# Input rows of a sample kept together in DRAM, in place of one unbroken piece per load

### Which function is being tuned?

```python
xt = jnp.transpose(x, (0, 2, 1))
had = jnp.einsum('bhd,bmd->bhmd', xt, xt)     # (B, 64, 32, 64)
had = had.reshape(B, F, D, D)                 # F = 32, D = 64
iu, ju = jnp.triu_indices(D, k=1)
V = had[:, :, iu, ju]                         # (B, 32, 2016)
return V.reshape(B, -1)
```

### Which lines change?

The input in DRAM is no longer rearranged by load. It lies tile by tile, sample by sample, with the 32 rows of a sample together. A load still brings the same rows to the same place in SBUF, but its source now has one part per partition at a distance of `X` = 2048 float32, 8 KB; before, the parts of 1, 2 or 4 KB followed each other without a gap. The loads, their order, engines and waits, the multiplications and the stores are as they were; the rearrangement on the host is outside the measured time.

```diff
         def load(engine, n):
             t, j0, j1 = LOADS[n]
-            rows = bass.AP(x_dram.tensor, (t * X + j0 * ROW) * P, [[(j1 - j0) * ROW, P], [1, (j1 - j0) * ROW]])
+            rows = bass.AP(x_dram.tensor, t * P * X + j0 * ROW, [[X, P], [1, (j1 - j0) * ROW]])
             engine.dma_start(x[:, t * X + j0 * ROW:t * X + j1 * ROW], rows).then_inc(rows_loaded[n], 16)
...
-    x_pieces = np.empty((CORES, TILES * P * X), x.dtype)
-    for t, j0, j1 in LOADS:
-        at = (t * X + j0 * ROW) * P
-        x_pieces[:, at:at + (j1 - j0) * ROW * P] = x[:, t, :, j0:j1].reshape(CORES, -1)
+    x_pieces = np.ascontiguousarray(x).reshape(CORES, TILES * P * X)
```

### Where does the old version spend its time?

How to read it: one execution, slowest core, us unless ns; L and a number is a source line. 1 busy time by engine, 2 the same in 40 slices (tenths; PEclk the granted TensorE clock), 3 DMA queues, 4 the chain that set the end, 5 groups by cost and what they waited for, 6 DMA issues and landing times.

```text
span 197.8 us, 231 instructions; the slowest of 8 cores (196.5 to 197.8 us)
## 1 busy us (share of the span) xinstructions
DVE 145.0 (73%) x127; POOL 0.2 (0%) x4
## 2 busy tenths in 40 slices
DVE  2999999999999999999999999999694000000000
POOL 0000000000000000000000000000000000000000
DMA  6999999999999999999999999999999999999996
GB/s 95 318 398 378 348 350 359 348 353 358 361 358 356 354 335 356 346 347 358 357 352 358 343 356 351 344 353 345 356 354 355 342 369 348 350 359 351 334 367 263
DMA packets 9650, 68.18 MB, mean 345 GB/s; under 512 B 1072, under 2 KB 1328, under 8 KB 4656
## 3 DMA queue, kind: packets, MB, share of 16 engines
q1 hardware_dynamic: 8784, 66.46, 95.9%
q10 hardware_dynamic: 864, 1.70, 2.8%
HBM read 2.10 MB, written 66.06 MB: 344 GB/s over the span
## 4 chain that ended last, share of the span: by engine, by line
DMA 42%; DVE 33%; issue 0%; SPq 0%; DVEq 0%
DMA unit_dram<-products 41%; DVE products L161 33%; DMA x<-x_dram 1%; SPq L201 0%; SPq L200 0%; DVEq L171 0%
## 5 line engine op out<-in xcount | busy, mean ns | idle before, releaser
L161 DVE TENSOR_TENSOR products<-x 128x256 f32<-128x256 f32 (+4 forms) x127 | 145.0, 1224 | 5.5 <-DMA x<-x_dram 3.6
L243 POOL MEMSET const-uint8-127<- 128x1 uint8 x1 | 0.1, 102 | 0.0
L243 POOL MEMSET const-bfloat16-1.0<- 128x1 bf16 x1 | 0.1, 101 | 0.0
L243 POOL MEMSET const-float32-0.0<- 128x1 f32 x1 | 0.1, 98 | 0.2 <-issue 0.2
L243 POOL MEMSET const-float32-1.0<- 128x1 f32 x1 | 0.1, 98 | 0.0
## 6 DMA issues: line engine op xcount, KB each, us to landing
unit_dram<-products SPq DMA_DIRECT2D x10, 1312.0 KB, 7.7
unit_dram<-products SPq DMA_DIRECT2D x9, 1344.0 KB, 7.6
unit_dram<-products SPq DMA_DIRECT2D x8, 1376.0 KB, 8.1
unit_dram<-products SPq DMA_DIRECT2D x14, 512.0 KB, 9.8
unit_dram<-products SPq DMA_DIRECT2D x6, 1024.0 KB, 15.1
unit_dram<-products SPq DMA_DIRECT2D x2, 2048.0 KB, 19.4
unit_dram<-products SPq DMA_DIRECT2D x4, 992.0 KB, 5.5
unit_dram<-products SPq DMA_DIRECT2D x1, 3200.0 KB, 22.2
```

The source lines that it names most:

```text
L161: return nc.vector.tensor_tensor(out, in0, in1, MULT)
L243: nc = bacc.Bacc("TRN2", target_bir_lowering=False, num_devices=CORES)
```

### How fast was the old version?

| | |
|---|---|
| time, median of 3 runs | 199.4 us (199.16 to 199.7) |
| time of the profiled execution | 199.18 us |
| its span, slowest core (all cores) | 197.8 us (196.5 to 197.8) |
| VectorE busy | 145.0 us (73%), 127 instructions |
| DMA | 9650 packets, 68.18 MB, mean 345 GB/s |
| one load of 128 KB, issue to landing | 2.9 us (SyncE), 3.1 us (ScalarE) |
| four loads of 256 KB on ScalarE's queue, median | 7.3 us |

### What was predicted before the run?

The prediction took the DMA engines as the bound. Load cost within some 3% (up to 0.2 us) and a first landing moved by at most 0.1 us gave 199.4 us, no change, range 198.8 to 200.5 us.

### Faster or slower?

Change in run time: +1.1%.

The changed kernel took 201.66 us (median of 4 runs, 201.29 to 201.87) against 199.54 us before: a ratio of 1.0109, 95% interval 1.0089 to 1.0129. It is slower by 2.1 us.

A forecast was written before the change was run, and what follows sets the result against it.

The forecast's parts named there:

- bound by the DMA engines: Whole kernel: DMA engines busy nine tenths or more in every slice but the first and last; 66.06 of 68 MB are stores.
- The packets stayed as they were: ScalarE's queue: 864 packets for six loads expected to stay, of 1, 2 and 4 KB, only read from new places.
- the two places where the change could act: First load, 2.87 us of waits before the first product, and engine time load packets take from stores, 6.8 us in all.
- The rival that it gave, load packets a fifth longer: All loads: scattered reads lengthen packets a fifth, losing 1.4 us, 200.8 us; chance of slower by over 0.3% was 0.17.
- the price of a read at the new place: All loads: reads 8 KB apart expected to cost within some 3% of what they cost now, up to 0.2 us.
- the first landing to move by 0.1 us at most: Start of the kernel: landing of the first load, VectorE's only wait for a load, expected to move at most 0.1 us.

### Why was the prediction wrong?

The main cause of the 2.1 us: with the rows of a sample together, one load reads its pieces at a distance of exactly 8 KB, and in these runs, in which all eight cores load at once, a part of the reads at that distance is slow. It costs in two places, both in the first 20 us. The first load, which VectorE needs before it can do anything, lands 3.1 to 5.2 us after its issue in place of 2.5 to 3.4, and the stores, which fill the DMA engines to the end, begin late with it. And the four later loads hold the DMA engines longer while stores want them: their packets take 59 to 72 us in sum in place of 43 to 47. With these four in unbroken pieces and only the earlier loads at 8 KB it was 47 to 63 us, so their own distance is a part of that, not all. That the distance is the cause is shown by samples 9 KB apart, equally scattered: 1.0013 times the time before (1.0000 to 1.0026), where 8 KB took 1.0109 and in a second measurement 1.0126. That the lateness of the first load counts is shown by putting it alone, 128 KB of 2 MB, back into an unbroken piece: 1.0029 (1.0002 to 1.0056). Which place is the larger is not shown. Single cores lost some 2 us by either one alone: 200.0 us with a late start and 367 GB/s from 10 to 20 us, 199.8 us with an early start and 333 GB/s there, where the slowest core before took 197.8 us and moved 386 GB/s.

What held. The kernel is bound by the DMA engines: from 20 us on it moves 352 GB/s in both forms, and the end moved with the bytes that were missing by 20 us. The packets stayed as they were, 864 on ScalarE's queue and 9650 in all. The prediction named the two places where the change could act, the first load and the engine time of load packets, and both were hit. The rival that it gave, load packets a fifth longer, came out in size on the slowest core: ScalarE's queue took 2.8% of 197.8 us of the engines (5.5 us) before and 3.4% of 200.3 us (6.8 us) after. But the fifth is luck. It is the net of two unlike parts, the packets of the four later loads with 69.5 us in sum in place of 43.2, and those of the 512 KB load with 20.4 in place of 38.9.

The step that failed is the price of a read at the new place. "I expect reads 8 KB apart to cost within some 3% of what they cost now" had no row behind it: the trace of the kernel before holds no load whose pieces lie apart. From equal packet counts and sizes the prediction went on to equal packet times, and these are two things: the packets of the four later loads took about 1.4 times as long (64 us in sum, before 45, means of the eight cores). On this the Trainium skill, in "Perfetto Trace Analysis", section "Contiguity and DMAs", says that contiguity matters for a DMA only within a partition's line in SBUF. The runs agree as far as contiguity goes: with samples 9 KB apart, as broken up as with 8 KB, the kernel took 1.0013 times its time before. They don't show the layout in DRAM to be free: with the same lines in SBUF and the same packets, 8 KB made the kernel 1.1% slower, and the measurement decides.

The other miss is "the first landing to move by 0.1 us at most". From the slowest core before to the slowest after it moved by 1.6 us, from 2.9 to 4.5 us, and the chain there waits 5.56 us for loads in place of 2.87 us, in the end for the second one. The prediction knew that this wait stands on the chain, but its rival priced only engine time, 1.4 us, and so came to 200.8 us; the run took 201.66. Engine time can't price it: in the first 4 us, before any store, the DMA engines of the slowest core are busy for a share of 0.28 in place of 0.68 and move 0.21 MB in place of 0.42. Half of the first load's packets start by about 2.5 us, as before, but 43 of the 128 start after 3.3 us, before none, the last of them at 4.8 us in place of 3.1, and the landing is seen only after it. Time in which an engine has no packet delays the load and is not in its busy time.

The two places, the late start and the later loads' long packets, are not a plain sum. Putting the half of the samples that is loaded first (tile 0) alone back into unbroken pieces gave 1.0014 (0.9992 to 1.0037), the other half (tile 1) alone 1.0045 (1.0024 to 1.0066); the two losses that were left add up to less than the whole. The time is that of the slowest of eight cores, and in the full change one core is hit in both places: its slowest core moved 4.96 MB by 20 us, that with tile 0 in pieces 5.29 MB, that with tile 1 in pieces 5.45 MB, that of the kernel before 5.96 MB; their spans are 200.3, 199.8, 199.1 and 197.8 us. That both halves fall on the same core is read from these profiles; how often it does was not measured, and the profiles with one half in pieces are of another chip.

The Trainium skill, in "DMA: Bandwidth & Descriptors", section "Latency and other measured facts", reports copies slowed by row pitches that are large powers of two, from 207 GB/s at 512 KiB to 103 GB/s at 4 MiB, where a pad of 4 KiB brought back 214 GB/s, and calls its explanation, streams in lock step that meet on the memory's channels, an inference. The runs here agree in kind, at far smaller distances: with 8 KB and 16 KB the kernel loses 1.0 to 1.3%, with 9 KB 0.13%. Whether reads meet in the memory, and where, no run here shows; that twice the distance leaves half as many places to meet and so costs more is contradicted by 16 KB (1.0099), which is no worse than 8 KB.

### What carries over to other kernels?

Equal packets are not equal reads: when a layout in DRAM changes, ask for the distance between the pieces that one load reads at the same time, and keep it off 8 or 16 KB, by unbroken pieces or by a pad (1 KB behind each 8 KB brought back nearly all of the time here; other distances and fewer cores were not tried). Look first at the load that the first instruction waits for, and price its landing apart from the engines' busy time. In a kernel that, like this one, then runs at the DMA limit to its end, bytes not moved in the first microseconds are not caught up, so compare the bytes moved by a given time rather than the average rate.

### What was not expected of the hardware?

A distance of 8 KB between reads of 1 to 4 KB hits the cores unevenly: in the profiled execution of the change four cores ended at 198.9 to 200.3 us and four at 197.7 to 198.6 us, and in the second measurement the spread was 197.5 to 201.3 us, where before it was 196.5 to 197.8 us (in other executions of the kernel before, single cores took up to 199.1 us). Most packets are as quick as before (the median of the first load's is 46 ns in both), and the loss comes from a part of them that starts late or takes long. Doubling the distance to 16 KB left the late start (6.06 us on the slowest core) and did not lengthen the later loads' packets further: 48 to 63 us in sum on the eight cores, after 59 to 72 at 8 KB.
